# Graph attention on one core: the inverse root in three steps, and another order for the first tile and the weights

**Profiler page.** One profiled execution on the slowest core, in us unless ns is written; L12 is line 12 of the kernel. 1 busy time (PEld: TensorE's weight loads), 2 busy tenths in 40 slices (PEclk: granted clock), 3 DMA queues, 4 the chain that ended last, 5 costly groups with the idle time before them and its releaser, 6 DMA issues. The chain is left out here.

```text
span 1036.7 us, 28202 instructions
## 1 busy us (share of the span) xinstructions
PE 976.3 (94%) x8656; PEld 949.5 (92%) x8656; DVE 877.3 (85%) x3275; ACT 771.9 (74%) x1732; POOL 510.9 (49%) x955
## 2 busy tenths in 40 slices
PE   4779999899998999899998999989999899999995
PEld 4679999899998999899998999989999899999984
DVE  4599999788997899888997889978899789988973
ACT  4578887687886887778786887768778688778752
POOL 2043454645545554544555455464555555545543
PEclk9999999899998999989998999989999899999998
DMA  4244554345443465435543455444545355544331
GB/s 132 81 124 125 146 151 123 106 131 164 127 132 110 128 164 137 125 104 150 148 126 102 126 163 141 126 108 133 157 129 134 108 142 140 144 119 128 102 75 29
DMA packets 212662, 130.65 MB, mean 126 GB/s; under 512 B 38736, under 2 KB 203100, under 8 KB 212508
## 3 DMA queue, kind: packets, MB, share of 16 engines
q1 hardware_dynamic: 211716, 128.24, 45.4%
q10 hardware_dynamic: 792, 0.53, 0.2%
HBM read 71.83 MB, written 39.85 MB: 108 GB/s over the span
## 5 line engine op out<-in xcount | busy, mean ns | idle before, releaser
L1040 POOL TENSOR_SCALAR a_line<-w,a_bias 128x256 f32<-128x256 f32 x512 | 265.4, 518 | 453.6 <-DVE w L1748 405.1
L1251 PE MATMUL bank<-pt,nat_sb 128*65 128x128 f32 x2048 | 271.6, 277 | 0.3
L1725 DVE CUSTOM_DVE_ANT_0 w<-bank,mask_rows 128x256 f32<-128x256 f32 x512 | 196.0, 419 | 73.5 <-issue 67.1
L1748 DVE SCALAR_TENSOR_TENSOR w<-w,shift,a_line 128x256 f32<-128x256 f32 x512 | 229.1, 486 | 26.9 <-POOL a_line L1040 26.7
L1498 ACT ACTIVATE pt<-bank 128x512 f32<-128x512 f32 x256 | 154.1, 602 | 122.5 <-PE bank L1203 116.6
L1251 PEld LDWEIGHTS bank<-pt,nat_sb 128*65 128x65 f32 x2048 | 236.5, 140 | 0.8 <-issue 0.8
L1480 ACT ACTIVATE mask_own<-bank,mask_bias 128x512 bf16<-128x512 f32 x256 | 176.8, 691 | 2.2 <-PE bank L1228 2.2
L1737 DVE TENSOR_TENSOR onehot<-val,counts_to 128x512 fp32r<-128x512 f32 x256 | 175.5, 686 | 2.2
L1203 PE MATMUL bank<-ident,w 128*128 128x128 f32 x1024 | 157.2, 277 | 0.0
L1489 ACT ACTIVATE t_sb<-bank 128x512 fp32r<-128x512 f32 x256 | 151.9, 593 | 5.1 <-PE bank L1216 4.8
L1192 PE MATMUL bank<-t_sb,q_hi 128*128 128x256 f32 x512 | 144.7, 304 | 2.7 <-DVE wmax L1725 2.4
(11 more groups left out here) (135 smaller groups left out, 1621.2 us busy)
## 6 DMA issues: line engine op xcount, KB each, us to landing
adj_in<-in_adj_dram SPq DMA_DIRECT2D x64, 512.0 KB, 3.9
mask_store<-mask_own SPq DMA_DIRECT2D x64, 512.0 KB, 3.2
mask_rows<-mask_store SPq DMA_DIRECT2D x512, 64.0 KB, 2.4
o_pairs<-o_turned SPq DMA_DIRECT2D x128, 128.0 KB
stack_store<-h_stack SPq DMA_DIRECT2D x8, 512.0 KB, 3.4
x_rows<-in_x_dram SPq DMA_DIRECT2D x8, 256.0 KB, 4.3
x_res<-in_x_dram SPq DMA_DIRECT2D x16, 128.0 KB, 2.3
out_dram<-x_res SPq DMA_DIRECT2D x16, 128.0 KB, 2.1
```

The lines of the kernel that those rows point to most:

```text
L1040: nc.gpsimd.tensor_scalar(a_line[:, i % 2, :], w[:, i, :], 5.0, a_bias[:, i:i + 1], ALU.mult, ALU.add)\
L1251: last = pe.matmul(o_part[0:D + 1, P * u:P * u + P], nat_sb[:, t % 2, p % 4 * 2 + u, k, :], pt[:, p % 2, u, k, :], start=(k == 0), stop=(k ...
L1725: nc.vector.tensor_tensor_reduce(w[:, i, :], row_bank[:, SLOTS * u:SLOTS * u + SLOTS], mask_rows[:, t % 2, p % 4 * 2 + u, :], 0.25, LEAST_ ...
L1748: nc.vector.scalar_tensor_tensor(w[:, i, :], w[:, i, :], shift[:, i:i + 1], a_line[:, i % 2, :], ALU.add, ALU.max).then_inc(y_ready, 1)
```

**Timings so far.**

- median of the runs: 1035.13 us
- the profiled execution, its own time: 1038.54 us
- its span in the trace: 1036.7 us
- TensorE matmul busy: 976.3 us, 94%
- VectorE busy: 877.3 us, 85%
- ScalarE busy: 771.9 us, 74%
- GpSimd busy: 510.9 us, 49%
- mean granted TensorE clock: 0.972
- from 60 to 1000 us: matmuls L1283 waiting for VectorE's `o_all`: 18.7 us in 9 waits, longest 3.3
- from 60 to 1000 us: VectorE's `w` L1748 waiting for GpSimd's `a_line`: 26.0 us in 13 waits, longest 4.1
- the value folding's matmuls (L1124 to L1130): from 22.00 to 28.72 us
- two lines `a_line` on GpSimd (L1040): 1.12 us

**Computes.**

```python
def ref(x, edges, Wq, bq, Wk, bk, Wv, bv, edge_bias, Wp, bp):   # x (8, 1024, 64), edges (8, 1024, 1024)
    h = relu(layernorm(x))
    q, k, v = [(h @ W + c).reshape(b, m, 8, 64) for W, c in ((Wq, bq), (Wk, bk), (Wv, bv))]
    scores = einsum('bmhd,bnhd->bhmn', q, k) / 8
    scores = leaky_relu(scores + edge_bias[edges], 0.2)
    scores = where(edges > 0, scores, -1e9)
    attn = softmax(scores)
    return x + einsum('bhmn,bnhd->bmhd', attn, v).reshape(b, m, 512) @ Wp + bp
```

**Patch.** The inverse root is run in three parts at lags 23, 25 and 27 in place of one at 22, and the later steps of the normalisation (`NORMED`, `HIGH`, `LOW`, `TURN_H`, `STORE_H`) lie four steps later. The first tile's counts, ranks, one-hot columns and masks are computed before the steps, between the turning and the folding of the weights. The value weights and the output constant are folded during the first score steps; the constant of the heads keeps its place ahead of the steps. The first four pieces of queries alternate between two banks, and the first half of the betas has a bank of its own; the second half comes eight steps after it, not four. The score, line, exponential and output stages of all graphs are as before.

```diff
-    MASK, MASK_OUT, MASK_IN, TFILL, QFILL, BETA, COLSUM, VEC = 10, 14, 15, 13, 9, 10, 18, 26
+    MASK, MASK_OUT, MASK_IN, TFILL, QFILL, BETA, COLSUM, VEC = 10, 14, 15, 13, 9, 14, 18, 26
     SCORE, A_LINE, Y, TURN, PV, X_ADD, MOVE_O, PROJ, NORM, SUM, OUT = 17, 19, 20, 21, 22, 24, 26, 31, 32, 34, 35
     K0 = 32
 
-    X_LOAD, CENTER, SQUARES, VARIANCE, RSTD, NORMED, HIGH, LOW, TURN_H, STORE_H = 8, 19, 20, 21, 22, 25, 26, 27, 30, 35
+    X_LOAD, CENTER, SQUARES, VARIANCE, RSTD, NORMED, HIGH, LOW, TURN_H, STORE_H = 8, 19, 20, 21, 23, 29, 30, 31, 34, 39
...
-        fold_banks, value_banks = (row_bank, turned_bank), (turn_banks[1], turn_banks[0])
+        fold_banks, value_banks = (row_bank, turned_bank), (turned_bank, turn_banks[0])
...
-                g = every(b, s, lag + 4 * half, PPG)
+                g = every(b, s, lag + 8 * half, PPG)
...
+        def q_dst(b, y, c):
+
+            return row_bank if b == 0 and y == 0 and c % 2 else misc
+
+        def beta_dst(g, half):
+            return turned_bank if g == 0 and half == 0 else misc
...
-            def inverse_roots(g):
+            def inverse_roots(g, k):
 
                 var, root, part = row_var[:, tiles_of(g)], row_rstd[:, tiles_of(g)], newton[:, g % 2]
-                pool.wait_ge(var_ready, g + 1)
-                nc.gpsimd.tensor_scalar(root.bitcast(I32), var.bitcast(I32), -0.5, 1597463007.0, ALU.mult, ALU.add)\
-                    .then_inc(newton_steps, 1)
-                n = 13 * (g - 1) + 1
-                for i in range(3):
-                    pool.wait_ge(newton_steps, n)
-                    nc.gpsimd.tensor_tensor(part, root, root, ALU.mult).then_inc(newton_steps, 1)
-                    pool.wait_ge(newton_steps, n + 1)
-                    nc.gpsimd.tensor_tensor(part, part, var, ALU.mult).then_inc(newton_steps, 1)
-                    pool.wait_ge(newton_steps, n + 2)
-                    nc.gpsimd.tensor_scalar(part, part, -0.5, 1.5, ALU.mult, ALU.add).then_inc(newton_steps, 1)
-                    pool.wait_ge(newton_steps, n + 3)
-                    nc.gpsimd.tensor_tensor(root, root, part, ALU.mult).then_inc(newton_steps, 1)
-                    n += 4
+                n = 13 * (g - 1) + 1 + 4 * k
+                if k == 0:
+                    pool.wait_ge(var_ready, g + 1)
+                    nc.gpsimd.tensor_scalar(root.bitcast(I32), var.bitcast(I32), -0.5, 1597463007.0, ALU.mult, ALU.add)\
+                        .then_inc(newton_steps, 1)
                 pool.wait_ge(newton_steps, n)
-                pool.nop(nofuse=True).then_inc(rstd_ready, 1)
+                nc.gpsimd.tensor_tensor(part, root, root, ALU.mult).then_inc(newton_steps, 1)
+                pool.wait_ge(newton_steps, n + 1)
+                nc.gpsimd.tensor_tensor(part, part, var, ALU.mult).then_inc(newton_steps, 1)
+                pool.wait_ge(newton_steps, n + 2)
+                nc.gpsimd.tensor_scalar(part, part, -0.5, 1.5, ALU.mult, ALU.add).then_inc(newton_steps, 1)
+                pool.wait_ge(newton_steps, n + 3)
+                nc.gpsimd.tensor_tensor(root, root, part, ALU.mult).then_inc(newton_steps, 1)
+                if k == 2:
+                    pool.wait_ge(newton_steps, n + 4)
+                    pool.nop(nofuse=True).then_inc(rstd_ready, 1)
...
-                g = coming(b, s, RSTD)
-                if g is not None:
-                    inverse_roots(g)
+                for k in range(3):
+                    g = coming(b, s, RSTD + 2 * k)
+                    if g is not None:
+                        inverse_roots(g, k)
...
+            def fold_constants():
 
                 pe.wait_ge(wp_landed, 16 * 3)
-                pe.wait_ge(ones_ready, 1)
-                pe.wait_ge(bias_products, PAIRS)
-                for a, rows in enumerate(both):
-                    for c in range(PAIRS):
-                        pe.matmul(value_banks[a][0:D, D * c:D * c + D], wvT[rows, c, :], wp_in[rows, c, :], start=True, stop=True)
-                    sums = value_banks[a][:, 328:332]
-                    pe.matmul(sums, ones[rows, :], bqk[rows, :], start=True, stop=False)
-                    pe.matmul(sums, ones[0:1, :], eb_row[:, a, :], start=False, stop=True)
+                pe.wait_ge(bias_products, 2)
+                sums = turn_banks[1][:, 0:H]
+                pe.matmul(sums, ones, bqk[:, :], start=True, stop=False)
+                pe.matmul(sums, ones[0:1, :], eb_row, start=False, stop=True).then_inc(fold_ready, 1)
+
+            def fold_values(a):
+
+                rows = both[a]
                 for c in range(PAIRS):
-                    pe.matmul(value_banks[0][:, 256:256 + D], ones, wp_bv[:, c, :], start=(c == 0), stop=False)
-                pe.matmul(value_banks[0][:, 256:256 + D], ones[0:1, :], bp_row, start=False, stop=True).then_inc(fold_ready, 1)
+                    last = pe.matmul(value_banks[a][0:D, D * c:D * c + D], wvT[rows, c, :], wp_in[rows, c, :], start=True, stop=True)
+                last.then_inc(fold_ready, 1)
+
+            def fold_output():
+                pe.wait_ge(bias_products, 2 + PAIRS)
+                for c in range(PAIRS):
+                    pe.matmul(value_banks[1][:, 256:256 + D], ones, wp_bv[:, c, :], start=(c == 0), stop=False)
+                pe.matmul(value_banks[1][:, 256:256 + D], ones[0:1, :], bp_row, start=False, stop=True).then_inc(fold_ready, 1)
...
+            pe.wait_ge(ident_ready, 1)
+            pe.wait_ge(plain_ready, 1)
+            pe.wait_ge(consts_ready, 7)
+            count(0, 0, 0, row_bank)
+            turn_adj(0, 0, 0)
+            rank(0, 0, 0)
+            pe.wait_ge(weights_in, 16 * 6)
+            for src, dst, c0 in ((wq_in, turn_banks[0], 0), (wk_in, turn_banks[0], 256), (wv_in, turn_banks[1], 0)):
+                for c in range(PAIRS):
+                    pe.transpose(dst[:, c0 + D * c:c0 + D * c + D], src[:, P * c:P * c + P], ident[0:D, 0:D])
+            pe.transpose(turn_banks[1][:, 256:268], vec_rows, ident[0:12, 0:12]).then_inc(w_turned, 1)
+            for j in range(2):
+                gather_masks(0, 0, j, (m_bank, t_bank)[j])
+            pe.wait_ge(wT_ready, 4)
             fold_scores()
-            pe.wait_ge(plain_ready, 1)
-            for s in range(COUNT + 1):
-                step(0, s)
+            for j in range(2):
+                gather_masks(0, 0, 2 + j, (m_bank, t_bank)[j])
+            fold_constants()
             pe.wait_ge(nl_lo, 1)
             for j in range(2):
-                turn_rows(0, j, (t_bank, m_bank)[j])
-            pe.wait_ge(consts_ready, 7)
-            for s in range(COUNT + 1, QFILL):
-                step(0, s)
-            fold_values()
+                turn_rows(0, j, (misc, turn_banks[0])[j])
             pe.wait_ge(folded, 6)
             pe.wait_ge(stack_copied, 2)
-            for s in range(QFILL, K0):
+            for s in range(K0):
                 if s == SCORE:
+                    pe.wait_ge(heads_ready, 1)
+                if s == TURN:
+                    pe.wait_ge(hi_weights, 9)
+                if s == PV:
+                    pe.wait_ge(hi_weights, 10)
                     pe.wait_ge(folded, 8)
-                    pe.wait_ge(hi_weights, 10)
                 step(0, s)
+                if s in (SCORE, SCORE + 2):
+                    fold_values((s - SCORE) // 2)
+                if s == SCORE + 1:
+                    fold_output()
...
+            squares(0)
+            act.wait_ge(var_ready, 1)
+            nc.scalar.activation(row_std[:, tiles_of(0)], row_var[:, tiles_of(0)], ACT.Sqrt).then_inc(std_ready, 1)
+            copy_adj(0, 0)
+            act.wait_ge(w_turned, 1)
+            for dst, src in ((wqT, turn_banks[0][:, 0:256]), (wkT[:, :, 0:D], turn_banks[0][:, 256:512]),
+                             (wvT, turn_banks[1][:, 0:256])):
+                nc.scalar.activation(dst, src.rearrange("p (c d) -> p c d", d=D), ACT.Copy)
+            nc.scalar.activation(wkT[:, :, D], turn_banks[1][:, 260:264], ACT.Copy)
+            nc.scalar.activation(temp[:, 2816:2828], turn_banks[1][:, 256:268], ACT.Copy).then_inc(wT_ready, 4)
+            for j in range(2):
+                copy_masks(0, 0, j, (m_bank, t_bank)[j])
+            high(0)
+
+            act.wait_ge(consts_ready, 7)
+            nc.scalar.activation(flag_parts[:, 2:3], zeros[:, 0:1], ACT.Exp)
             high_weights()
-            for s in range(COUNT + 1):
+            for j in range(2):
+                copy_masks(0, 0, 2 + j, (m_bank, t_bank)[j])
+            for j in range(2):
+                copy_turned(0, j, (misc, turn_banks[0])[j][:, :])
+            for s in range(K0):
                 step(0, s)
-            for j in range(2):
-                copy_turned(0, j, (t_bank, m_bank)[j][:, :])
-            value_weights()
-            for s in range(COUNT + 1, K0):
-                step(0, s)
+                if s in (SCORE + 1, SCORE + 3):
+                    value_weights((s - SCORE - 1) // 2)
...
```

(112 more changed lines are left out.)

71 lines of the change are left out of this document (14 added, 57 removed).

**Outcome.** Change in run time: -2.6%.

The changed kernel takes 1008.52 us, the median of four runs from 1007.01 to 1010.69 us, against 1035.72 us for the kernel before. The ratio is 0.9738, with a 95% interval of 0.9713 to 0.9763: 27.2 us less. The profiled execution of the kernel after took 1007.57 us; its trace spans 1005.8 us, 30.9 us less than that of the kernel before. The profiled execution of the kernel before was longer than any of its timed runs, so differences between the two traces come out larger than 27.2 us.

A forecast was written before the change was run, and what follows sets the result against it. The prediction took the matmul engine to bound the kernel away from its start and end. From 1035.1 us it took 30 (six waits), 2 (second graph's root) and 12 (start), giving 991 us, range 982 to 1004.

The forecast's parts named there:

- the price of the dip: Once per graph, VectorE waits for GpSimd's line and TensorE for VectorE: 3.0 us idle plus about 2 us slow matmuls.
- Why the dip would go: Inverse root cut into thirds of about 1.6 us, two steps apart, each fitting in steps without head sums or a conversion.
- All six waits should go: 30 us: In the six graphs normalised after the filling, the wait of 5 us each should vanish, 30 us in all.
- 2 us for the second graph's root, in the filling stage: Splitting the second graph's inverse root, which runs in the filling stage, gives perhaps 2 us more.
- The start: Queries about 6 us sooner, 7 us less from there to the scores, about 1 us given back: net 12 us.
- the term of 1 us: At the start, value folding put between the first scores gives back about 1 us of the gain.
- The other side: Early counting and masks delay weights; late normalised rows make next graph's queries wait 6 us a graph: 1040 us; slower 0.02.

**Why the prediction was partly right and wrong in its size.**

The main cause of the measured gain is that GpSimd's inverse root no longer falls in a step that also holds the head sums. Moving it from lag 22 to lag 23, unsplit and as the only change, took the kernel before from 1036.0 to 1018.8 us; in the changed kernel with an unsplit root, lag 22 in place of 23 took it from 1009.3 to 1027.2 us. The rest, 7.8 us (1016.3 us with the split and its later lags alone against 1008.5 us), comes from the other edits; with the betas back at their old lags the kernel took 1008.6 us, so it comes from the new order at the start. The forecast was 44 us less, 991 us with a range up to 1004; measured were 27.2 us less. Of the 44 us, 30 were to come from six graphs, which gave 21.7 by the traces, and 14 from the start and the first graph, which gave 7.0. Steps are numbered by lag here: a graph's are 17 to 48.

- **What bounds the kernel, and the price of the dip: right.** The forecast was 5 us in each of six graphs, 3 us idle and 2 us at the lower clock. The step with the dip, 24, went from 8.89 to 3.51 us, 5.4 us.
- **Why the dip would go: half right.** The forecast put the root into steps without head sums, and that is what helped. But it reasoned with length: a third of the root fits beside the lines in a step, of which 3.8 us less 1.1 us are free. Unsplit at lag 23 in the changed kernel the root took 4.2 us, VectorE did not wait for its lines behind it, and the kernel took 1009.3 us, so at that lag the cut is not needed. Thirds at lags that do hold head sums were not run, so whether the cut alone would have been enough is not shown.
- **"All six waits should go: 30 us": the waits went, the sum was mis-sized.** The six graphs gained 21.7 us, 3.6 us each: 5.4 us for the dip less 1.75 us of new waits. This is the first term that failed: the forecast put new waits at nothing and did not ask what VectorE would do where the moved stages now land. Of the new waits, 0.35 us came with the second half of the betas in step 23 (gone with the betas at their old lags), 0.36 us at step 28 with the root's third part (absent in the changed kernel with the root in one step), and 1.0 us at steps 32 and 40 with the later normalisation (absent when it keeps its lags). No arrangement that was run is free of them: each has others in their stead, and a middle graph takes 119.2 to 119.8 us in all six kernels without the dip, where 123.0 less 5.4 would be 117.6.
- **2 us for the second graph's root, in the filling stage: wrong.** With the split alone the first graph took 116.2 us, 1.1 us more than before. There was no dip to remove: head sums begin only at lag 34, and in the trace of the kernel before that root runs on GpSimd from 67.05 to 71.61 us, in one step, and VectorE does not wait for a line until the first dip, which ends at 191.49 us. That row, open before the change, already told the meeting with the head sums from the length of the root.
- **The start: right to the first scores, wrong behind them.** Forecast were 6 us to the first queries and 7 us more to the scores; measured 5.9 and 7.1. Forecast was that folding the values among the scores gives 1 us back; the first graph gave 5.9 us back, of which 1.1 us are the first graph's loss with the split alone. With the folding ahead of the steps instead, the scores came 3.8 us later, the first sixteen score steps took 4.7 us less, and the total was the same (1008.9 us). So the term of 1 us was mis-sized: what the folding among the scores brought with it is nearer 4.7 us. Its matmuls take 2.9 us of that; the mean granted clock from 36 to 76 us was also lower with it (0.83 against 0.96), and the two were not separated. The first steps had no room for it on the path: from 36 to 62 us VectorE's step behind the scores waits for TensorE for 4.8 us with the folding there and for 1.4 us without.
- **The other side: did not come.** No new wait of 6 us stood at the next graph's queries.

Most of the new waits are one instruction of VectorE that became longer; it adds a term to the output rows (L1832 before, L1847 after). In the changed kernel it went from 0.25 to 0.60 us in step 28 and the step from 3.49 to 3.85 us; from 0.28 to 1.04 us in step 32 and the step from 3.60 to 4.35 us; from 0.31 to 0.60 us in step 40 and the step from 3.56 to 3.85 us. That is 1.4 of the 1.75 us. With the root at lag 23 as the only change, steps 32 and 40 keep their lengths, and step 28 has it: from 0.25 to 0.88 us, and the step from 3.49 to 4.13 us. The timeline of the changed kernel at step 32, where LOW (L1656, VectorE's subtraction that makes the low part of the normalised rows) has just run in step 31:

```profile
330.59 0.68 DVE L1656 TENSOR_TENSOR h_nl<-x_rows,h_nl 128x512 fp32r<-128x512 f32 x1
...
333.06 1.05 POOL L1029 TENSOR_SCALAR adj_bf<-adj_in 128x1024 bf16<-128x1024 int32 x1
...
333.15 1.03 DVE L1847 SCALAR_TENSOR_TENSOR x_res<-vecs,alone,x_res 128x64 f32<-128x64 f32 x1
...
334.10 0.41 DVE L1851 TENSOR_TENSOR o_all<-bank,den_inv 128x256 f32<-128x256 f32 x1
...
334.66 0.68 PE L1299 MATMUL bank<-w_pair,o_pairs 128*128 128x128 f32 x4 [0.56 <-DVE o_all L1851]
```

LOW makes VectorE 0.7 us later, so GpSimd's line and the conversion L1029 behind it come later too, and the conversion now runs beside L1847. That instruction takes 0.24 to 0.28 us in the 15 places of this trace where GpSimd does nothing beside it, and 1.03 us here: it ends at 334.18, 0.07 us after the conversion's end at 334.11. In the whole trace 27 of its 64 runs start while the conversion is under way, and each ends 0.07 to 0.13 us after the conversion. `o_all` is late by as much, and TensorE waits 0.56 us for it. The Trainium skill says in "SBUF — State Buffer", section "Who interferes with whom", that a VectorE instruction with two inputs in SBUF contends with a GpSimd instruction that reads SBUF. The same section says of VectorE's two-port modes that whoever issues first holds the shared pair of ports for the whole instruction, and the other is blocked. The trace agrees with the first: both inputs of L1847 are in SBUF. It behaves as the second describes: it starts 0.09 us after the conversion and ends only behind it. That LOW is what makes the two meet here is argued from this timeline and not isolated by a run.

The kernel before with the root at lag 23 shows the same at its own LOW (L1613, step 27):

```profile
327.06 0.68 DVE L1613 TENSOR_TENSOR h_nl<-x_rows,h_nl 128x512 fp32r<-128x512 f32 x1
...
329.54 1.04 POOL L1017 TENSOR_SCALAR adj_bf<-adj_in 128x1024 bf16<-128x1024 int32 x1
...
329.77 0.89 DVE L1832 SCALAR_TENSOR_TENSOR x_res<-vecs,alone,x_res 128x64 f32<-128x64 f32 x1
```

In the kernel before itself, LOW runs at 330.26 us, the conversion is over at 333.78 us, and L1832 comes behind it:

```profile
332.74 1.04 POOL L1017 TENSOR_SCALAR adj_bf<-adj_in 128x1024 bf16<-128x1024 int32 x1
...
333.93 0.24 DVE L1832 SCALAR_TENSOR_TENSOR x_res<-vecs,alone,x_res 128x64 f32<-128x64 f32 x1
```

There VectorE had got ahead of TensorE during the dip: LOW starts 1.06 us before the step's copy of the keys, and with the root at lag 23 only 0.10 us before it. So part of what the dip cost had been paying for work of VectorE, which may be why its end did not give 5.4 us; this too is argued.

**What to carry to other kernels.**

Before a long chain on a helper engine is cut up, look at what it meets in its step and how far ahead of its use its product is made; here one number, the lag, gave 17.2 of the 18.8 us that the split and its later lags gave. Count the gain of a removed stall as an upper bound: the engines next in line may have slack because of it, and small waits come back in the steps where moved stages land. Work moved "into idle time" at the start can cost its full length and more when the idle engine's results are what the others wait for; measure it both ways, as here 4.7 us against 3.8.

**What the runs showed of the hardware that was not expected.**

A VectorE instruction of 128x64 elements took 0.25 us alone and 1.03 us beside a GpSimd conversion of 1.05 us, and so lengthened TensorE's step by 0.75 us. In the changed kernel TensorE was busy for 2.00 of 2 us both from 46 to 48 us, at a granted clock of 0.50, and from 56 to 58 us, at 1.00. A matmul of 128x256 (L1367) took 0.41 us in the first stretch and 0.28 us at 55 us, so a busy share of one was no sign of speed.
